# A Perceiver-style block on one core: the query, key and value weight loaded in thirds after the second tile's context, and the output weight's low half computed by GpSimd

**Trace summary.** The page is one execution under the profiler, slowest core; times in us unless marked ns, Lnnn a source line. Parts: engine busy times, 40 slices in busy tenths (PEclk is TensorE's granted clock), DMA queues, the critical chain, the costliest instruction groups (busy, mean ns, idle before and its releaser), DMA issues.

```text
span 679.4 us, 11428 instructions
## 1 busy us (share of the span) xinstructions
PE 637.9 (94%) x4079; PEld 502.0 (74%) x4079; DVE 432.4 (64%) x1051; ACT 288.4 (42%) x693; POOL 112.9 (17%) x110
## 2 busy tenths in 40 slices
PE   5889899999999999999899789999999999999994
PEld 4545658576776757889778777888888888888882
DVE  4338765665565557776866666666666666666662
ACT  3244312313132236532633344555555555555551
POOL 0211010120201000000202542211111111111111
PEclk9999999999999999999899699999999999999998
DMA  8999843527071500131704948888787888888811
GB/s 300 425 398 362 266 168 138 173 90 261 1 262 55 207 1 1 63 124 41 333 1 63 293 152 287 270 289 281 274 283 273 278 286 283 289 282 280 278 19 19
DMA packets 31512, 138.40 MB, mean 204 GB/s; under 512 B 9962, under 2 KB 11882, under 8 KB 24700
## 3 DMA queue, kind: packets, MB, share of 16 engines
q1 hardware_dynamic: 26076, 127.92, 51.8%
q0 software_dynamic: 5408, 10.11, 7.0%
HBM read 120.53 MB, written 18.95 MB: 205 GB/s over the span
## 4 chain that ended last, share of the span: by engine, by line
PE 59%; issue 25%; DVE 6%; POOL 3%; ACT 2%; POOLq 0%; DVEq 0%
PE bank L811 20%; PE bank L831 5%; PE bank L820 4%; PE bank L833 4%; PE bank L832 4%; PE bank L410 3%; PE bank L774 3%; PE bank L760 2%; PE bank L602 1%; PE bank L603 1%; PE bank L604 1%; POOL x_all L1112 1%; PE bank L473 1%; PE bank L486 1%; POOL rstd L1094 1%
## 5 line engine op out<-in xcount | busy, mean ns | idle before, releaser
L811 PE MATMUL bank<-scratch,stream 128*128 128x160 f32 x1024 | 143.7, 301 | 2.2 <-ACT scratch L1063 1.3
L811 PEld LDWEIGHTS bank<-scratch,stream 128*128 128x128 f32 x1024 | 141.1, 190 | 5.4 <-ACT scratch L1063 1.6
L1624 DVE TENSOR_TENSOR w2lo<-stream,w2hi 128x512 fp32r<-128x512 f32 x128 | 87.7, 685 | 41.0 <-ACT w2hi L1057 40.9
L1057 ACT ACTIVATE w2hi<-stream 128x512 fp32r<-128x512 f32 x128 | 77.1, 615 | 0.0
L1168 POOL DMA_INDIRECT out<-late,tokens x16 | 21.8, 1365 | 204.4 <-DVE late L1612 204.4
L831 PE MATMUL bank<-w2hi,h1hi 128*128 128x512 f32 x128 | 52.1, 407 | 0.0
L1626 DVE TENSOR_TENSOR h1lo<-scratch,h1hi 128x128 fp32r<-128x128 f32 x128 | 37.4, 292 | 20.7 <-ACT h1hi L1065 20.6
L833 PE MATMUL bank<-w2hi,h1lo 128*128 128x512 f32 x128 | 50.1, 392 | 0.0
L832 PE MATMUL bank<-w2lo,h1hi 128*128 128x512 f32 x128 | 49.9, 390 | 0.0
L1094 POOL TENSOR_TENSOR rstd<-ve,mhalf 128x1 f32<-128x1 f32 x24 | 13.2, 549 | 201.7 <-DVE ve L1191 201.7
L1612 DVE SCALAR_TENSOR_TENSOR late<-bank,stageB,late 32x512 f32<-32x512 f32 x48 | 35.9, 747 | 15.0 <-ACT late L1072 13.9
(11 more groups left out here) (241 smaller groups left out, 1197.9 us busy)
## 6 DMA issues: line engine op xcount, KB each, us to landing
stream<-w SPq DMA_DIRECT2D x32, 2048.0 KB, 7.8
stream<-ctx_tr SPq DMA_DIRECT2D x8, 2048.0 KB, 7.8
stream<-ctx_nat SPq DMA_DIRECT2D x8, 2048.0 KB, 7.8
dispatched<-stageB SPq DMA_DIRECT2D x1, 5120.0 KB, 31.3
late<-dispatched SPq DMA_DIRECT2D x15, 256.0 KB
stream<-wqkv SPq DMA_DIRECT2D x1, 3072.0 KB, 24.5
stage<-phi SPq DMA_DIRECT2D x8, 256.0 KB, 7.7
out<-x_all SPq DMA_DIRECT2D x1, 2048.0 KB, 7.3
```

Source lines behind the costliest of these rows:

```text
L811: last = nc.tensor.matmul(bank[2 + f % 2][:, 0:CAP], W1[q][:, k, f * P:(f + 1) * P], bufT[q][:, k, :], start=(k == order[0]), stop=(k == o ...
L1057: nc.scalar.activation(w2hi[:, f, :], W2[q][:, f, :], ACT.Copy).then_inc(s["m_w2hi"], 1)
L1624: v.tensor_tensor(w2lo[:, f, :], W2[q][:, f, :], w2hi[:, f, :].bitcast(F32), ALU.subtract).then_inc(s["m_w2lo"], 1)
```

**Timings so far.**

| what | before |
|---|---|
| median of three runs | 683.42 us |
| profiled execution | 681.24 us, span 679.4 us |
| TensorE busy, whole span | 637.9 us (94%) |
| VectorE / ScalarE / GpSimd busy | 432.4 / 288.4 / 112.9 us |
| TensorE busy, 40 to 45 us | 2.85 of 5 us |
| TensorE busy, 55 to 60 us | 3.41 of 5 us |
| TensorE busy, 70 to 80 us | 7.59 of 10 us |
| TensorE busy, 85 to 100 us | 15 of 15 us |
| granted TensorE clock, 20 to 100 us | 1.00 |
| load of Wqkv | 3072 KB, lands 24.5 us after its issue |
| first body (tile 0's stage b, tile 1's stage a) | about 45 to 82 us |

**Computes.**

```python
# layer 1: cross-attention, context of 512 rows for each of the 16 steps
Q, K, V = ln(x) @ Wq.T + bq, ctx @ Wk.T + bk, ctx @ Wv.T + bv
w = softmax(Q @ K.T * 512**-0.5 + (b_risk + b_prio - b_impl) * phi)
x = x + w @ V
# layer 2: linear attention, 16 heads of 32
q, k, v = split(ln(x) @ W_qkv)
q, k = rope(q), rope(k)
qf, kf = elu(q * 32**-0.5) + 1, elu(k) + 1
o = (qf @ (kf.T @ v)) / max(qf @ kf.sum(), 1e-6)
x = x + o @ W_out
# layer 3: causal grouped-query attention, then 16 experts, top 2, capacity 160
x = x + attention(ln(x) * w1 + b1) @ Wproj.T
x = x + experts(ln(x) * w2 + b2)
```

**Patch.**

`Wqkv` (3 MiB) is no longer loaded behind the first tile's loads. It is loaded as three column blocks of 1 MiB (query, key, value), each with a semaphore of its own, issued right after the second tile's `ctxT`; the second tile's `phi` and `ctxN`, `Wout` and `Wfq` are issued after them, with the same waits as before. ScalarE's split of each block waits for that block alone. ScalarE makes `WoutHi` before b2(0) instead of after b3(0), and `WoutLo` is made by four GpSimd subtractions behind a_xb(2), not by VectorE between b_state(0) and b_div(0).

```diff
--- before.py
+++ after.py
@@ -327,7 +327,6 @@
             sp.dma_start(bvb[:, :], bv).then_inc(s["x_in"], 16)
             sp.dma_start(ctxN, ctx_nat[0].rearrange("p (b k e) -> p b k e", b=NB, k=DK)).then_inc(s["ctx_in"], 16)
             sp.dma_start(WvT, wv).then_inc(s["wv_in"], 16)
-            sp.dma_start(Wqkv, wqkv).then_inc(s["wqkv_in"], 16)
 
             def load_tile(m):
                 sp.wait_ge(s["a_s"], m)
@@ -339,7 +338,15 @@
                 sp.dma_start(ctxN, ctx_nat[bass.ds(m, 1)].rearrange("o p (b k e) -> p (o b) k e", b=NB, k=DK)
                              ).then_inc(s["ctx_in"], 16)
 
-            load_tile(1)
+            sp.wait_ge(s["a_s"], 1)
+            sp.dma_start(ctxT, ctx_tr[1].rearrange("p (b k t) -> p b k t", b=NB, k=DK)).then_inc(s["ctxT_in"], 16)
+            for w in range(3):
+                c = slice(w * D, (w + 1) * D)
+                sp.dma_start(Wqkv[:, :, c], wqkv[:, :, c]).then_inc(s[f"wqkv_in{w}"], 16)
+            sp.wait_ge(s["a_mx"], 1)
+            sp.dma_start(bias, phi[1]).then_inc(s["phi_in"], 16)
+            sp.wait_ge(s["a_u"], 1)
+            sp.dma_start(ctxN, ctx_nat[1].rearrange("p (b k e) -> p b k e", b=NB, k=DK)).then_inc(s["ctx_in"], 16)
             sp.dma_start(Wout, wout).then_inc(s["wloop_in"], 16)
             sp.dma_start(WfqT, wfq).then_inc(s["wloop_in"], 16)
 
@@ -589,7 +596,7 @@
                 if o == 0:
                     pe.wait_ge(s["c_lo"], (4, 7)[batch])
                 if batch == 0:
-                    pe.wait_ge(s["w_lo"], 5 * DK + o + 1)
+                    pe.wait_ge(s["w_lo"], 4 * DK + o + 1)
                 if n == 1:
                     pe.wait_ge(s["a_x1"], NT)
                 if o < 2:
@@ -649,7 +656,7 @@
                 pe.wait_ge(s["filled"], 4)
                 pe.wait_ge(s["p_me"], DK + 1)
                 b3(0), a2(2, range(1, 2)), b4(0), a7_part(1, range(2, DK)), b5(0), a2(2, range(2, DK))
-                pe.wait_ge(s["w_lo"], 5 * DK)
+                pe.wait_ge(s["wout_lo"], DK)
 
             pe.wait_ge(s["p_me"], DK)
             a2(0), fold_vectors()
@@ -733,7 +740,7 @@
             weighted_t(1), weighted(3), weighted_t(2), weighted_t(3)
 
 
-            pe.wait_ge(s["w_lo"], 5 * DK + 6 + REP)
+            pe.wait_ge(s["w_lo"], 4 * DK + 6 + REP)
             pe.wait_ge(s["d_hi"], 2 * CH)
             def cumulate(h):
 
@@ -972,19 +979,19 @@
             def weights(lo, hi):
                 for n in range(lo, hi):
                     c = slice(n // DK * D, n // DK * D + D)
+                    act.wait_ge(s[f"wqkv_in{n // DK}"], 16)
                     copy(WqkvHi[:, n % DK, c], Wqkv[:, n % DK, c], "w_hi")
 
             a1(1), a3(0), a4(0)
             a5(0), a2(1, psB0), a6(0, first=True)
-            act.wait_ge(s["wqkv_in"], 16)
             weights(0, 7), a3(1), weights(7, 10), a4(1), weights(10, 12)
             for k in range(DK):
                 copy(WvHi[:, k, :], WvT[:, k, :], "w_hi")
-            b1(0), a5(1), a1(2), a6(1), b2(0), b2v(0), b3(0)
+            b1(0), a5(1), a1(2), a6(1)
             act.wait_ge(s["wloop_in"], 32)
             for k in range(DK):
                 copy(WoutHi[:, k, :], Wout[:, k, :], "w_hi")
-            b5(0), a2(2)
+            b2(0), b2v(0), b3(0), b5(0), a2(2)
 
             def body(i, last=False):
                 b1(i)
@@ -1114,6 +1121,11 @@
             def body(i, first=False, last=False):
                 first or (rsqrt_both(i - 1), a_bias(i + 1))
                 last or (rsqrt("a", i + 2), a_xb(i + 2))
+                if first:
+                    for k in range(DK):
+                        pool.wait_ge(s["w_hi"], 4 * DK + k + 1)
+                        nc.gpsimd.tensor_tensor(WoutLo[:, k, :], Wout[:, k, :], WoutHi[:, k, :].bitcast(F32), ALU.subtract
+                                                ).then_inc(s["wout_lo"], 1)
                 rsqrt("b", i + 1)
 
             rsqrt("a", 0)
@@ -1436,9 +1448,6 @@
                 dve.wait_ge(s["w_hi"], 3 * DK + k + 1)
                 v.tensor_tensor(WvLo[:, k, :], WvT[:, k, :], WvHi[:, k, :].bitcast(F32), ALU.subtract).then_inc(s["w_lo"], 1)
             a_low(1), b_turn(0), b_rope(0), b_feat(0), a_rowc(2), b_state(0)
-            for k in range(DK):
-                dve.wait_ge(s["w_hi"], 4 * DK + k + 1)
-                v.tensor_tensor(WoutLo[:, k, :], Wout[:, k, :], WoutHi[:, k, :].bitcast(F32), ALU.subtract).then_inc(s["w_lo"], 1)
             b_div(0), a_out(1), b_norm(1, lin=0)
             with dve.Fori(1, NT - 2) as i:
                 body(i)
```

**Outcome.** The edit hardly moved the run time (+0.28%).

The changed kernel takes 685.24 us (median of 20 runs, 682.80 to 687.09) against 683.19 us before (20 runs, 681.78 to 685.27): ratio 1.0028, 95% interval 1.0016 to 1.0040. It is slower by some 2 us. The 20 runs come in two groups. Seven, with a mean granted clock of 0.986, took 682.80 to 683.36 us; the other thirteen, at 0.984 or 0.982, took 685.11 to 687.09 us.

The account below looks back on a forecast made before the run. The prediction took TensorE to bound the kernel, with the load queue limiting the changed stretch. Late phi +0.9, slowed VectorE +0.5 and relief at b_div(0) -1.3 summed to +0.1 us on 683.42; it expected 683.3 us, 681.0 to 685.2.

Parts of the forecast that it names:

- TensorE bounds the kernel and only its waits count: Around the first body: TensorE is the limit, idle for short waits only, the longest 2.36 us for the second tile's ctxT.
- GpSimd slows VectorE, and 0.5 us of it reaches the first tile's state product: Ahead of b3(0): GpSimd's four operations slow VectorE's WvLo subtractions and rope sum; some 0.5 us is lost there.
- 1.3 us comes back where VectorE is relieved: Just before b_div(0): 2.50 us of work leaves VectorE, and of TensorE's 1.33 us wait there 1.3 us is gained.
- The queue runs dry, phi slips by 3.5 us, 0.9 us is lost: Second tile's loads: queue empty some 3.5 us, phi lands near 49.4 instead of 45.9 us, a4(1) about 0.9 us later.
- The gain at the context: Ahead of a3(1): ctxT overtakes Wqkv and the 2.36 us wait goes; kept in full only if the queue hardly runs empty.
- The sum of the parts: Whole kernel: +0.9 + 0.5 - 1.3 = +0.1 us on 683.42 us, no difference that can be told; chance 0.55 within 0.3%.

**Why the prediction was wrong.**

The main cause of the 2 us is TensorE's lower granted clock behind a wait that the change made longer, in the first body. GpSimd's four subtractions for the output weight's low half slow VectorE, TensorE waits 2.11 instead of 0.93 us for the features of the first tile, and in the profile behind that wait the granted clock was 0.57 over 4 us: most of that time ran at the lower of the two levels, 1.2 instead of 2.4 GHz. With the wait filled by eight products that nothing reads, and all else as in the change, the clock stayed at 1.00 and the kernel took 683.32 against 683.07 us, ratio 1.0000 (0.9989 to 1.0010), where the change has 1.0028 (1.0016 to 1.0040). None of those 12 runs had a mean clock under 0.984, as 8 of the change's 20 had.

The forecast was 683.3 us, 681.0 to 685.2, no difference that can be told; it is 685.24 us, just above the range and slower beyond the interval. Its terms:

- **TensorE bounds the kernel and only its waits count.** Right as a frame, and too narrow: a wait was also followed by slower products. No term of the sum stood for the clock, and this is the step that failed. Between VectorE's first subtraction for the value weight and the transposes of tile 1's second stage, the kernel took 20.41 us before, 21.82 us after, and 20.45 us with the filled wait, so the clock cost 1.4 us in the profiled run. An outcome on the slower side, with a longer wait ahead of this product and what follows from it, was not named.
- **GpSimd slows VectorE, and 0.5 us of it reaches the first tile's state product.** The mechanism was right, the size too small by 0.7 us. The four value weight subtractions took 3.59 instead of 2.48 us and the rope sum 1.60 instead of 1.23; 1.2 us of these 1.5 us came through (the wait 2.11 against 0.93). The row of before already said that there was no slack: TensorE stood idle for 0.93 us in front of this product, waiting for the last VectorE operation of that very chain. Moving the four GpSimd operations behind that operation, with all else as in the change, gave 681.75 against 682.69 us, ratio 0.9991 (0.9978 to 1.0004), and a wait of 0.93 us. The price had been read from two subtractions of the kernel before, 2.00 us beside a GpSimd operation instead of 1.37; the undisturbed pair took 1.27 us in its trace.
- **1.3 us comes back where VectorE is relieved.** Right. The 1.33 us of idle time ahead of the first linear output's transposes is gone. With GpSimd out of VectorE's way the stretch named above is 19.25 instead of 20.41 us.
- **The queue runs dry, phi slips by 3.5 us, 0.9 us is lost.** The chain was right, its size too large, and the loss is too small to be told in the whole time. The DMA engines moved 82 instead of 418 GB/s from 30 to 32 us, phi landed 3.4 us later, and the 2.36 us wait for the context went; 0.79 us of waiting for the second tile's transposed query stayed in its place, which the forecast did not have. In a profile of the new loads in which the first tiles ran at full clock (the change with GpSimd's subtractions behind VectorE's chain), phi landed 2.8 us later, and the transposes behind the second tile's scores came at 51.67 instead of 51.05 us, of which 0.14 us was there before the loads could matter: 0.5 us, not 0.9. The loads alone gave a ratio of 1.0004 (0.9992 to 1.0016). With phi ahead of the weight it was 1.000: VectorE's seven subtractions, ahead of the scores in its program, then ended the wait. The gain at the context was not to be had through loads alone.
- **The sum of the parts.** That the forecast's sum came out near nothing was partly luck: the loads were put 0.4 us too high and the wait 0.7 us too low. At full speed the gain and the wait of the output weight's part cancel (1.3 against 1.2 us; the stretch named above took 20.45 us with the wait filled and 20.41 us before). The loss of the median is some 2 us, and the one lower clock that a trace shows behind the wait cost 1.4 us. Seven of the 20 runs, at a mean clock of 0.986, took 682.80 to 683.36 us, within the range of the kernel before; the thirteen at 0.984 or 0.982 took 685.11 to 687.09 us. Where the clock fell is known for the one traced run alone.

The contention agrees with what the Trainium skill, SBUF — State Buffer, section "Who interferes with whom", states: a VectorE instruction with two SBUF inputs contends with a GpSimd instruction that reads SBUF. Here the subtractions with both inputs in SBUF were slowed beside GpSimd's work (3.59 instead of 2.48 us for four), and the products of the rope, which read a PSUM bank, kept their 0.68 us beside it.

What stays open is the other lower clock, at 36 to 40 us in the profile of the change, worth 1.6 us there. It is not what the change brought: the profiles with the loads alone (ratio 1.0004) and with the output weight's part alone show it too, and it is absent from others. Nor does every long wait bring the clock down. With VectorE making the output weight's low half early the wait was 3.05 us, and the profiled run kept its clock and took 684.62 us, while three others, at a mean clock of 0.982, took 686.14 to 686.82 us. And the late phi leaves a wait of 2.3 us of its own ahead of the transposes behind the second tile's scores: in the profile with the filled wait the clock fell to 0.50 behind it, in the profile with GpSimd's subtractions behind VectorE's chain it stayed at 1.00. What part this second place has in the change's 20 runs is not shown; the loads alone lost nothing that can be told.

**What to carry to other kernels.**

Before handing work to GpSimd, look for what VectorE runs at the same time with two inputs in SBUF, and whether TensorE already waits for the end of that chain; if it does, what VectorE loses reaches TensorE (1.2 of 1.5 us here). Place such work beside VectorE operations that read PSUM: one added wait turned a loss of 0.28% into a ratio of 0.9991 (0.9978 to 1.0004), no difference to the kernel before that can be told. A wait that grows from one to two microseconds may cost more than its length: here 1.2 us of waiting and 1.4 us of slower products behind it. Filling it with products that nobody reads is a cheap test for that. A transfer that is moved behind another's buffer wait can leave the queue empty, and what stood behind it slips too, by some 3 us here.

**What the hardware showed that was not expected.**

- A wait of 2.11 us, in a stretch where TensorE was otherwise nearly always busy, was followed by a granted clock of 0.57 and 0.65 over 4 us in the two profiles with it; the profiles with 0.92 to 0.95 us at that place (four, that of before among them) had 1.00. The same eight small products took 1.87 and 1.92 us instead of 1.06. The length of the wait alone does not decide: behind 3.05 us at that place, 2.36 us ahead of the second tile's query product in the kernel before, and 2.32 us ahead of its score transposes the clock stayed at 1.00 in the profiles, and behind 2.33 us there it fell to 0.50 in another.
- The lower clock is not certain in a run: the same kernel kept 0.986 on average in 7 of 20 runs and fell to 0.982 in 8. The Trainium skill, TensorE: Matmul & The Clock Gate, section "What's actually happening", states that the gate's observation of activity runs freely and is not reset when a kernel starts, so that the moment of a change of level shifts between runs. The spread of these 20 runs agrees with it, but no trace here shows where the level changed in the runs that were not profiled.
- GpSimd's subtraction of 128x512 fp32 took 1.43 us beside VectorE (5.71 us for four) and 1.34 us later on (5.37 us for four), over twice VectorE's 0.62 us.
